# Local attention: the turned global probabilities are copied out of PSUM by VectorE, and the steps of a tile stand in another order

## What was changed

VectorE has a new step, `keep_global`, which ScalarE had before. It waits for the turned global probabilities of the tile and, in the same step of the loop, stands behind the third group's normalisation. The calls in the steps of VectorE, ScalarE and TensorE are put in another order; GpSimd's are as they were.

```diff
--- VectorE
+            def keep_global(it, u):
+                dve.wait_ge(gpT_done, it + 1)
+                after(dve, y_done, it - 1)
+                nc.vector.tensor_copy(gpT[:, u].rearrange("p f q -> p (f q)"), bV[:, 0:2 * P]).then_inc(gpT_ready, 1)
...
                 if live(it):
                     smallest(it, u, 0)
-                if live(it - 1):
-                    normalise(it - 1, 1 - u, 2)
-                if live(it):
                     smallest(it, u, 1)
                 if live(it - 1):
                     normalise(it - 1, 1 - u, 3)
...
                     global_shift(it)
                     normalise(it, u, 0)
                     smallest(it, u, 2)
+                    normalise(it, u, 1)
+                    global_normalise(it)
                     smallest(it, u, 3)
-                    normalise(it, u, 1)
                 if live(it - 2):
                     add(it - 2)
                 if live(it):
-                    global_normalise(it)
+                    normalise(it, u, 2)
+                    keep_global(it, u)
                 if live(it - 2):
                     stats(it - 2)
--- ScalarE
-            def keep_global(it, u):
-                act.wait_ge(gpT_done, it + 1)
-                after(act, y_done, it - 1)
-                nc.scalar.activation(gpT[:, u].rearrange("p f q -> p (f q)"), bV[:, 0:2 * P], ACT.Copy).then_inc(gpT_ready, 1)
...
                 if live(it - 1):
-                    exps(it - 1, 1 - u, 2)
+                    exps(it - 1, 1 - u, 3)
+                    evict(it - 1, 1 - u, 1)
                 if live(it - 2):
-                    evict(it - 2, u, 3)
-                if live(it - 1):
-                    exps(it - 1, 1 - u, 3)
-                    keep_global(it - 1, 1 - u)
+                    keep_output(it - 2)
                 if live(it):
                     exps(it, u, 0)
-                if live(it - 1):
-                    evict(it - 1, 1 - u, 0)
-                if live(it - 2):
-                    keep_output(it - 2)
-                if live(it - 1):
-                    evict(it - 1, 1 - u, 1)
-                if live(it):
                     exps(it, u, 1)
                 if live(it - 1):
                     evict(it - 1, 1 - u, 2)
                 if live(it):
                     global_exp(it)
                     keep_values(it, u)
+                    exps(it, u, 2)
+                if live(it - 1):
+                    evict(it - 1, 1 - u, 3)
+                if live(it):
+                    evict(it, u, 0)
--- TensorE
                     logits(it, u, 0)
                 if live(it - 1):
                     global_turn(it - 1)
-                    turn(it - 1, 1 - u, 0)
+                    turn(it - 1, 1 - u, 1)
                 if live(it - 2):
                     values(it - 2, u)
                 if live(it - 1):
-                    turn(it - 1, 1 - u, 1)
+                    turn(it - 1, 1 - u, 2)
                 if live(it):
                     global_logits(it, u)
                     logits(it, u, 1)
                 if live(it - 1):
-                    turn(it - 1, 1 - u, 2)
+                    turn(it - 1, 1 - u, 3)
+                if live(it):
+                    local_values(it, u)
                 if live(it - 2):
                     project(it - 2, u)
                 if live(it):
-                    local_values(it, u)
-                if live(it - 1):
-                    turn(it - 1, 1 - u, 3)
+                    turn(it, u, 0)
```

## The computation

```python
logits = jnp.where(valid[None, None], einsum('bnqhd,bnkhd->bhnqk', qb, kn) * scale, NEG)
attn_local = jax.nn.softmax(logits, axis=-1)
out_local = jnp.einsum('bhnqk,bnkhd->bnqhd', attn_local, vn).reshape(B, N, H, Dh)
kg = k[:, ::W]
vg = v[:, ::W]
lg = jnp.einsum('bnhd,bghd->bhng', q, kg) * scale
attn_g = jax.nn.softmax(lg, axis=-1)
out_global = jnp.einsum('bhng,bghd->bnhd', attn_g, vg)
out = (out_local + out_global).reshape(B, N, C)
return out @ w_out + b_out
```

## Baseline

| what | value |
|---|---|
| time, median of 3 runs | 1817.9 us (1816.87 to 1821.1) |
| profiled execution, its own time | 1823.6 us |
| profiled execution, span | 1821.7 us |
| TensorE busy | 1709.8 us (94%) |
| VectorE busy | 1423.3 us (78%) |
| ScalarE busy | 1163.2 us (64%) |
| GpSimd busy | 290.8 us (16%) |
| mean granted TensorE clock | 0.973 |
| first and last exponential of local attention | 154.3 and 428.3 us |

### One profiled run, no edit

One profiled execution on the slowest core, in us unless ns is written; L12 is line 12 of the kernel. 1 busy time (PEld: TensorE's weight loads), 2 busy tenths in 40 slices (PEclk: granted clock), 3 DMA queues, 4 the chain that ended last, 5 costly groups with the idle time before them and its releaser, 6 DMA issues. The chain is left out here.

```text
span 1821.7 us, 49389 instructions
## 1 busy us (share of the span) xinstructions
PE 1709.8 (94%) x15940; PEld 1273.8 (70%) x15941; DVE 1423.3 (78%) x3546; ACT 1163.2 (64%) x3365; POOL 290.8 (16%) x629
## 2 busy tenths in 40 slices
PE   4888999997799999999999999999999999999997
PEld 2445777776577777777777777777777777777776
DVE  5888899997688888887888888888888887754445
ACT  1115999996366766766776677677677676633441
POOL 2223343340001001001001001001000000002551
PEclk9998999997599999999999999999999999999998
DMA  2008000001201001001001001001001000031225
GB/s 65 1 0 157 2 0 0 0 0 35 77 25 48 24 23 46 23 23 46 23 23 44 25 23 43 26 23 42 27 23 40 29 23 28 13 82 48 71 66 153
DMA packets 78964, 67.10 MB, mean 37 GB/s; under 512 B 15289, under 2 KB 67138, under 8 KB 78914
## 3 DMA queue, kind: packets, MB, share of 16 engines
q1 hardware_dynamic: 74562, 57.42, 10.8%
q0 software_dynamic: 4352, 9.05, 1.4%
HBM read 22.25 MB, written 18.25 MB: 22 GB/s over the span
## 5 line engine op out<-in xcount | busy, mean ns | idle before, releaser
L1365 DVE TENSOR_REDUCE smin<-psum 128x1 f32<-128x768 f32 (+7 forms) x512 | 369.0, 752 | 112.1 <-PE psum L1186 109.0
L1484 ACT ACTIVATE prob_long<-psum,smin 128x1024 f32<-128x1024 f32 (+3 forms) x256 | 243.6, 953 | 142.4 <-DVE smin L1365 142.2
L1202 PE MATMUL psum<-ident,prob_long 128*128 128x128 f32 x1664 | 236.5, 277 | 9.5 <-ACT probT_short L1493 9.3
L678 ACT ACTIVATE prob<-psum,smin 128x128 f32<-128x128 f32 x512 | 220.4, 713 | 24.2 <-DVE smin L613 23.7
L1202 PEld LDWEIGHTS psum<-ident,prob_long 128*128 128x128 f32 x1664 | 184.8, 141 | 37.4 <-issue 32.2
L1493 ACT ACTIVATE probT_long<-psum 128x512 f32<-128x512 f32 x256 | 152.4, 595 | 88.0 <-PE psum L1202 85.9
L1220 PE MATMUL psum<-probT_long,v 128*64 128x256 f32 (+1 forms) x1792 | 207.8, 371 | 0.0
L678 ACT ACTIVATION_READ_ACCUMULATOR prob<-psum,smin 128x1 f32 x512 | 199.2, 554 | 0.0
L1374 DVE TENSOR_SCALAR prob_long<-prob_long,recip 128x1024 f32<-128x1024 f32 (+3 forms) x256 | 171.0, 668 | 9.1
L1220 PEld LDWEIGHTS psum<-probT_long,v 128*64 128x64 f32 x1792 | 123.0, 136 | 61.2 <-issue 16.5
L1183 PE MATMUL psum<-kh,qh 64*128 64x512 f32 (+3 forms) x768 | 159.1, 404 | 4.1 <-issue 1.0
(11 more groups left out here) (248 smaller groups left out, 3652.5 us busy)
## 6 DMA issues: line engine op xcount, KB each, us to landing
xsb<-xT SPq DMA_DIRECT2D x33, 512.0 KB, 3.1
ws<-wqk SPq DMA_DIRECT2D x33, 256.0 KB, 2.3
rows_of_slots<-zero SPq DMA_DIRECT2D x9, 528.0 KB, 8.0
xg<-rows_of_slots SPq DMA_DIRECT2D x18, 264.0 KB
rows<-rows_of_tokens SPq DMA_DIRECT2D x64, 64.0 KB, 1.9
yg<-results_of_tokens SPq DMA_DIRECT2D x16, 256.0 KB, 3.9
rows_of_tokens<-xn SPq DMA_DIRECT2D x8, 256.0 KB, 2.3
out_x<-x SPq DMA_DIRECT2D x8, 256.0 KB, 2.5
```

The costliest lines, as they stand in the source:

```text
L678: last = nc.scalar.activation(prob[:, h, :], bS[g][:, (h % Q4) * P:(h % Q4 + 1) * P], ACT.Exp, bias=smin[:, h:h + 1], scale=-1.0, accum_ou ...
L1202: last = nc.tensor.transpose(bank[:, (k - first) * P:(k - first + 1) * P], prob[j % 2][:, h, k * P:(k + 1) * P], core.ident[:])
L1365: nc.vector.tensor_reduce(smin[:, j, h:h + 1], logit_bank(j, h)[:, 0:n], AX.X, ALU.min).then_inc(smin_ready, 1)
L1484: nc.scalar.activation(prob[j % 2][:, h, 0:n], logit_bank(j, h)[:, 0:n], ACT.Exp, bias=smin[:, j, h:h + 1], scale=-1.0, accum_out=sums[:, ...
```

## Forecast, written ahead of the run

The prediction took the bound of local attention to pass from ScalarE to VectorE, with a tile at 8.44 us instead of 8.55. 32 x 0.11 = 3.5 us less in all gave 1814.4 us, range 1810.5 to 1819.5.

## On the chip

Run time stayed within half a per cent, down by 0.34%.

The changed kernel takes 1813.71 us (median of 20 runs, 1808.63 to 1817.74) against 1819.11 us for the kernel before in the same comparison (20 runs, 1814.58 to 1829.24). The ratio is 0.9966, 95% interval 0.9955 to 0.9977: 0.34% faster, 6.2 us by the ratio, between 4.2 and 8.2 us.

A forecast was written before the change was run, and what follows sets the result against it.

The forecast's parts named there:

- ScalarE as the bound before, and the price of the copy: Local attention: ScalarE busy 45.00 of 45 us; losing the copy saves 0.27 us of a tile's 8.55, leaving 8.28.
- VectorE's need once it has the copy: Local attention, per tile: 8.55 - 0.45 us free time + 0.34 us copy = 8.44 us when packed.
- 0.45 us of free time: VectorE per tile: 0.37 us wait for the global logits plus 0.08 us by which records overlap.
- The bound passes from ScalarE to VectorE: Local attention: VectorE becomes the bound, so the tile gets 0.11 us shorter, not 0.27; 3.5 us over 32 tiles.
- the new order hides VectorE's waits: VectorE's tile: exponentials done before their normalisations, global logits before their minimum, with a few tenths to spare.
- the way to the slower side: TensorE full, VectorE stands 0.3 us before the copy; tile 8.74 us, kernel near 1824; slower by over 0.2%: 0.20.

## Review

### Why the prediction was right, and where it was not

The main cause of the 0.34% is that ScalarE, the engine that set the pace of local attention, lost one copy a tile. With the copy moved and the old order kept, the kernel took 0.9954 of its time and a tile 8.29 us, where it had been 8.55. With the new order and the copy left on ScalarE it took 1.0006 (0.9996 to 1.0015) and a tile 8.60 us. The order brings nothing. The ends of ScalarE's records show the same: they follow each other without a gap, 8.55 us a tile before and 8.29 with only the copy moved.

- ScalarE as the bound before, and the price of the copy. The prediction took the distance to the next start, 0.27 us, and not the 0.70 us of the record, which gave ScalarE a need of 8.28 us. That held: with the copy gone, tiles took 8.29 us in the old order, and 8.32 with the whole change, where ScalarE stands for about 0.03 us a tile.
- VectorE's need once it has the copy: this is the step that failed. The prediction packed VectorE to 8.44 us a tile, from its 0.45 us of free time against a copy of 0.34, and so took only 0.11 us a tile, 3.5 us in all. The price of the copy was right (0.33 us). The free time was mis-sized: VectorE had more than the idle column shows. Its reciprocal waited for ScalarE's sums under the tail of the record ahead of it (1.32 us for a pair of passes that takes 1.19 when the sums are there, and 0.64 for a single one that takes 0.60). These 0.13 + 0.04 = 0.17 us are no idle time in any row, and they vanish when ScalarE gets faster. Measured, VectorE needs 8.23 us, 0.21 less than predicted: with a second copy on VectorE, and GpSimd's product of queries and head masks cut from 4 x 128 to 4 x 1 columns, it ran without a gap at 8.56. The 0.04 us beyond the hidden waits are the copy's 0.33 for 0.34 and distances between rows that shrank by under 0.01 us each.
- The result of that: the tile fell by 0.23 us, 7.4 us in all, twice the 3.5 us that the prediction took, and 6.2 us were measured on the whole kernel (4.2 to 8.2). That the predicted 1814.4 us is so near to the measured 1813.71 is luck: the prediction took its 3.5 us off 1817.9, and the kernel before measured 1819.11 us in the comparison.
- The bound passes from ScalarE to VectorE: only just. VectorE's four normalisations a tile take 0.714 us in the mean where they took 0.692, since two of them now run beside GpSimd's work. That adds 4 x 0.022 = 0.09 us to 8.23, and 8.32 is what was measured. With GpSimd's product cut, the normalisations took 0.707 us and the tile 8.29, which is also what ScalarE needs.
- That the new order hides VectorE's waits: that held. No row of VectorE in the steady stretch has idle time before it, and TensorE, at 44.67 us of 45, still kept up with 8.32. So the way to the slower side that the prediction named, a TensorE that is truly full and makes VectorE stand 0.3 us in front of the copy, did not come.

What the prediction did not see at all is that the new order puts GpSimd's product beside a normalisation, which reads two operands from SBUF, where the old one had it beside the minimum passes over PSUM. In the whole change this costs VectorE 0.09 us a tile, and the tile 0.03, 8.32 against 8.29, as ScalarE needs 8.29 anyway. It could have cost far more: with one more copy on VectorE the product came first and the normalisation took 1.47 us in place of 0.69, a tile 9.35 us. With the product cut the same kernel took 8.56 us a tile. That the change met the cheaper of the two cases is luck too, as the prediction did not look at GpSimd.

Whether the whole change is slower than the move alone is not settled by the times: 0.9966 and 0.9954 have intervals that overlap. The tiles, 8.32 and 8.29 us, point that way.

### What to carry to other kernels

Where one in-order engine sets the pace, price what is taken off it by the distance between starts and not by the length of the record: here that was 0.27 us against 0.70, and the tile fell by 0.26 us in the old order. Whether such an engine is full shows in the ends of its records: here each kind of ScalarE's instructions ended at the same distance behind the one before it, wherever it stood in the tile, as long as ScalarE set the pace. On the engine that takes the work over, idle time in the rows is a lower bound of what is free: compare the distance from an instruction to one that waits for the slow engine with the same distance where it does not wait, and add the difference. Before reordering VectorE, look at which of its operations have two SBUF operands, and where GpSimd's long operations lie beside them; in these runs the minimum passes over PSUM were the place where they cost nothing.

### What the runs showed of the hardware

- A VectorE product of two SBUF operands (128x512) and a GpSimd product of two SBUF operands (128x512) hardly run at once. Alone they take 0.69 and 1.04 us. With GpSimd ahead by 0.12 us VectorE's took 1.47; with VectorE ahead by 0.19 us GpSimd's took 1.48. VectorE's minimum over PSUM beside the same product kept its 1.28 us for two passes, and GpSimd kept its 1.04.
- In the kernel before, the same exponential of 128x128 is recorded with 0.36 to 0.93 us, while the starts of neighbours stay 0.34 us apart. The median record fell from 738 to 408 ns with the change, and the work did not change. Starts once a tile were 8.40 and 8.68 us apart in turn, and the ends 8.55 each time.
